# Graph attention reordered: jobs of the next graph spread over the heads, sums on VectorE, normalising on ScalarE

## The chip, the cores and the metric

One core of a Trainium2 chip runs the whole program. The metric is the device time of one execution in microseconds. Its engines are TensorE (PE), VectorE (DVE), ScalarE (ACT), GpSimd (POOL) and SyncE (SP), which here issues most DMAs. Each works through its own instructions in order, and they meet at semaphores.

## The reference

Four layers act on x (16 graphs, 512 nodes, 128 features), each on a layer norm of x with a residual: graph attention, a mixture of eight experts, a graph convolution, and a multi-head attention. Only the first is changed:

```python
feat_proj = (feats @ fc_w + fc_b).reshape(bs, n, 8, 128).transpose(0, 2, 1, 3)
q = feat_proj @ q_w + q_b
k = feat_proj @ k_w + k_b
logits = q + swapaxes(k, -1, -2)
masked = leaky_relu(logits + (1 - adj) * -1e9, 0.01)
attn = softmax(masked, axis=-1)
out = (attn @ feat_proj).transpose(0, 2, 1, 3).reshape(bs, n, 1024)
out = sigmoid(out @ fp_w + fp_b + feats)     # feats = layernorm(x)
x = x + out
```

## The kernel before

`gat_layer` (from L106) does this layer graph by graph, and `B` is 16. The output projection is folded into the value weights (`value_w`, L376), so each head gives 128 output features that only have to be summed. The unnormalised softmax weight of a query and a key is the maximum of a query part and a key part times the adjacency: VectorE computes it as four 128x512 operations per head (`weights`, L540, operation L543), from `q_row`, a row of query terms that SP spreads over all partitions through DRAM (`spread`, L227). TensorE's `attend` (L435, matmuls L443) multiplies weights by values into one of two pairs of PSUM banks; column 129 gives the denominator. `collect` runs on three engines: VectorE adds `lone` and inverts (L552, L554), ScalarE scales four blocks into `head_share` (L325), GpSimd adds them into `acc` (L266). `weight`, `head_share`, `value` and the PSUM pairs are double.

While graph b's eight heads are attended, the next graph is prepared, in pieces. `stage0` casts the adjacency on ScalarE (L286), and on VectorE computes the statistics (L494 to L500), waits for GpSimd's power (L260) and normalises (L505). `stage1` transposes the adjacency (L395) and the normalised features (L402), which ScalarE moves to SBUF (L292, L294). `stage2` has the query and key logits and the degrees on TensorE (L410 to L417), and VectorE takes the key maximum and the sum of features (L511 to L518). `stage3` spreads the maximum and the mean value (L423, L424), VectorE forms key differences and starts `acc` (L522 to L533), ScalarE computes exponentials (L298 to L307). `values` (L432) multiplies features with value weights, ScalarE scales the results (L316). The last head of a graph, tanh (L331) and the residual (L559, L561) are done in the turn of the next graph.

The order of all this is written out by hand in one `turn(b)` for each engine, which a hardware loop repeats for b = 1 to 14, with turns 0 and 15 outside. On TensorE stage1 is after head 0, stage2 after head 1, stage3 after head 2, the values ahead of heads 4 to 7. On VectorE `stage0(b + 1)` is behind `weights(b, 1)` and ahead of `collect(b, 0)`:

```python
for h in range(1, H + 1):
    ...
    if h < H:
        weights(b, h)
    ...
    if h == 1 and not last:
        stage0(b + 1)
    collect(b, h - 1)
```

## Time and profile before

| | us |
|---|---|
| median of 3 runs (2540.73 to 2551.7) | 2541.81 |
| profiled execution | 2546.61 |
| its span | 2545.0 |
| TensorE busy, whole span | 2138.5 |
| VectorE busy | 1673.7 |
| ScalarE busy | 1138.7 |
| GpSimd busy | 726.1 |
| VectorE, weights L543 x512, busy | 448.2 |
| TensorE, attend L443 x4096, busy | 503.6 |
| GpSimd, adds L266 x128, busy | 187.3 |

The span is one execution seen by the hardware profiler, on its only core. The graph attention is its first 818 us. Busy time of an engine says how much it works; what sets the time is found where one engine waits for another. A row of a timeline joins neighbouring instructions of one kind: start, length, engine, line, operation, output and inputs, count, and in brackets the idle time ahead of them and what ended it.

### The profile page before, as it was taken

The page shows a single profiled execution, that of the slowest core. Times are in us where ns is not written, and L with a number is a line of the kernel's source. Part 1 is how long each engine was busy: PE and PEld are TensorE (multiplying, and loading weights), DVE is VectorE, ACT ScalarE, POOL GpSimd, SP SyncE. Part 2 cuts the span into 40 slices and gives each one's busy share as a digit, 9 for nine tenths or more (in the row PEclk, how much of TensorE's full clock was granted, in tenths as well). Part 3 has the DMA queues.
Part 4 walks back from the last instruction along what each step waited for, and adds up shares of the span by engine and source line. Part 5 has one row for each costly group of instructions (what it writes and reads, how often), then busy time and mean ns, then how long its engine had stood idle before and what let it go on. Part 6 is the DMA issues. An engine that isn't in the chain of part 4 may idle for free. (4 is left out here: it accounts for less than half of the span.)

```text
span 2545.0 us, 45716 instructions
## 1 busy us (share of the span) xinstructions
PE 2138.5 (84%) x14131; PEld 1365.0 (54%) x14131; DVE 1673.7 (66%) x3981; ACT 1138.7 (45%) x2538; POOL 726.1 (29%) x637
## 2 busy tenths in 40 slices
PE   5998998899897519956569999999999999999983
PEld 3777777777776417743334444444444444444441
DVE  3787787787788730027755777767777776767762
ACT  3454455445443204424425555544455454545551
POOL 0222222222223561037500232323222222222223
PEclk8999999999999559976769999999999999999995
DMA  3122122122211113211011111101111110111100
GB/s 112 56 83 79 54 79 81 55 77 67 71 54 60 61 57 126 84 43 31 17 32 33 33 37 37 36 15 29 37 32 37 37 37 16 27 37 33 36 6 9
DMA packets 86128, 123.49 MB, mean 49 GB/s; under 512 B 22997, under 2 KB 47705, under 8 KB 85977
## 3 DMA queue, kind: packets, MB, share of 16 engines
q1 hardware_dynamic: 77656, 107.32, 14.7%
q0 software_dynamic: 5248, 13.64, 1.7%
q8 instruction: 92, 1.51, 0.3%
q10 hardware_dynamic: 3072, 0.53, 0.1%
q14 instruction: 60, 0.48, 0.1%
HBM read 70.32 MB, written 19.14 MB: 35 GB/s over the span
## 5 line engine op out<-in xcount | busy, mean ns | idle before, releaser
L1811 ACT ACTIVATE a_prob<-banks,exp_scale 128x512 f32<-128x512 f32 x640 | 429.3, 686 | 451.7 <-PE banks L1899 298.5
L2074 DVE TENSOR_REDUCE a_top<-banks 128x1 f32<-128x384 f32 (+3 forms) x704 | 416.3, 636 | 174.1 <-PE banks L1958 169.2
L443 PEld LDWEIGHTS banks<-value,weight 128*128 128x128 f32 x4096 | 493.4, 200 | 57.4 <-issue 49.1
L443 PE MATMUL banks<-value,weight 128*128 (+1 forms) x4096 | 503.6, 284 | 17.4 <-DVE weight L543 15.5
L543 DVE SCALAR_TENSOR_TENSOR weight<-q_row,k_steep,adjT 128x512 f32<-128x512 f32 x512 | 448.2, 935 | 14.1 <-issue 8.1
L266 POOL TENSOR_TENSOR acc<-acc,head_share 128x512 f32<-128x512 f32 x128 | 187.3, 1464 | 518.3 <-ACT head_share L325 515.5
L1899 PE MATMUL banks<-q,k 98*128 98x512 f16 x640 | 248.6, 390 | 27.1 <-issue 13.7
L1956 PE MATMUL banks<-k,q 96*128 96x512 f16 (+3 forms) x1024 | 256.6, 308 | 12.7 <-DMA k<-k_lo 4.8
L325 ACT ACTIVATE head_share<-banks,rden 128x128 f32<-128x128 f32 x512 | 145.1, 365 | 203.7 <-DVE rden L554 203.7
L1916 PE MATMUL banks<-a_prob,a_v 128*32 128x512 f32 x1280 | 185.9, 655 | 24.1 <-ACT a_prob L1811 22.4
L1779 POOL TENSOR_TENSOR r<-s,neg_half 128x16 f32<-128x16 f32 x32 | 93.0, 2905 | 374.2 <-DVE s L2026 374.2
L1920 PE MATMUL banks<-a_prob,ones 128*32 128x512 f32 x1280 | 177.3, 627 | 0.0
L1958 PE MATMUL banks<-mask_qk,ident_bf 128*128 128x128 bf16 (+2 forms) x704 | 175.5, 249 | 0.0
L1956 PEld LDWEIGHTS banks<-k,q 96*128 96x128 f16 x1024 | 90.1, 100 | 136.9 <-DVE a_top L2074 62.8
L1899 PEld LDWEIGHTS banks<-q,k 98*128 98x128 f16 x640 | 64.8, 102 | 176.6 <-issue 86.6
L316 ACT ACTIVATE value<-banks,k_flat 128x128 f32 (+1 forms) x512 | 140.1, 412 | 2.6 <-PE banks L432 2.6
L432 PE MATMUL banks<-value_w,room 128*128 128x512 f32 x256 | 123.1, 603 | 2.1 <-ACT q_relu L303 1.5
L1770 POOL TENSOR_TENSOR mixw<-tok,gl 128x512 f32<-128x512 f32 x64 | 68.7, 1093 | 153.4 <-DVE gl L2120 141.8
L1111 DVE TENSOR_TENSOR y<-banks,room 128x512 f32 (+3 forms) x24 | 14.5, 603 | 146.3 <-PE banks L1082 146.3
L1920 PEld LDWEIGHTS banks<-a_prob,ones 128*32 128x32 f32 x1280 | 44.1, 117 | 108.4 <-issue 108.4
L1289 PE MATMUL banks<-adjT,u_part 128*128 128x512 f16 x128 | 60.4, 561 | 49.0 <-DVE u_part L1334 49.0
L1902 PE MATMUL banks<-mask_kq,ident_bf 128*128 128x512 bf16 x256 | 101.3, 396 | 0.0
(306 smaller groups left out, 3273.4 us busy)
## 6 DMA issues: line engine op xcount, KB each, us to landing
q_row<-q_spread SPq DMA_DIRECT2D x128, 256.0 KB, 3.5
room<-in_adj_dram SPq DMA_DIRECT2D x16, 1024.0 KB, 5.7
q<-q_hi SPq DMA_DIRECT2D x128, 128.0 KB, 2.3
q<-q_lo SPq DMA_DIRECT2D x64, 128.0 KB, 2.3
expert_in<-zero SPq DMA_DIRECT2D x8, 640.0 KB, 6.3
rows<-expert_in SPq DMA_DIRECT2D x8, 640.0 KB, 4.0
expert_out<-y POOLq DMA_DIRECT2D x8, 640.0 KB, 3.2
x_all<-in_x_dram SPq DMA_DIRECT2D x16, 256.0 KB, 2.9
```

Source lines behind the costliest of these rows:

```text
L266: nc.gpsimd.tensor_tensor(acc[:, s], acc[:, s], share[:, h % 2], ALU.add).then_inc(acc_ready, 1)
L316: m = nc.scalar.activation(value[:, b % 2, jt, h, 0:D], bank_t[i][:, k * D:(k + 1) * D], ACT.Copy, scale=k_flat[:, jt, h:h + 1])
L325: m = nc.scalar.activation(share[:, h % 2, it, :], bank_o[h % 2][:, it // 2, it % 2, 0:D], ACT.Copy, scale=rden[:, h % 2, it:it + 1])
L443: m = nc.tensor.matmul(bank_o[h % 2][:, it // 2, it % 2, :], weight[:, h % 2, jt, it * P:(it + 1) * P], value[:, b % 2, jt, h, :], start=( ...
L543: m = nc.vector.scalar_tensor_tensor(out=weight[:, h % 2, jt, :], in0=q_row[:, h, :], scalar=k_steep[:, b % 2, jt, h:h + 1], in1=adjT[:, b ...
L1811: nc.scalar.activation(prob[:, prob_slot(par, g), n, :], score_bank(g, n), ACT.Exp, scale=exp_scale[:, 0:1]).then_inc(prob_ready, 1)
L1899: m = nc.tensor.matmul(score_bank(g, n), k1[0:SPAN + 2, par, n, k], q1[0:SPAN + 2, par, n, :, s], start=True, stop=(sc != tc))
L1916: nc.tensor.matmul(att_bank[d, :], vals[:, par, tc, d], prob[:, prob_slot(par, g), n, :], start=first, stop=last)
L1920: m = nc.tensor.matmul(den_bank[d, :], ones[:, 0:HD], prob[:, prob_slot(par, g), n, :], start=first, stop=last)
L1956: nc.tensor.matmul(blocks[:, i, :], q1[0:SPAN, par, n, e, sc * P:(sc + 1) * P], k1[0:SPAN, par, n, 0:width], start=(i == 0), stop=False)
L1958: m = nc.tensor.matmul(blocks[:, :, width - P:width], ident_bf[:], mask_qk[:].unsqueeze(1).broadcast_to([P, len(experts), P]), start=False ...
L2074: nc.vector.tensor_reduce(top[:, sc, n, experts[0]:experts[-1] + 1], ps[:, 0:width].rearrange("p (e k) -> p e k", e=len(experts)), AX, ALU ...
```

## The change

TensorE, next to the heads of graph b: the transpose of x of graph b + 1 comes after head 0 (`turn_x`), logits after head 1, the key maximum and the adjacency transposes after head 2 (`spread_max`, `turn_adj`), the degrees after head 3, the values ahead of heads 4 to 7 as before. The query logits go to rows 32 to 39 of the bank of the key logits, no longer to a bank of the values. The sum of features comes from the accumulator output of ScalarE's copy of xnT, and its spread is a broadcast operand of the matmul.

VectorE computes the statistics two graphs ahead, in head 5's place, and does not normalise: GpSimd gives `rstd` and a shift, and ScalarE normalises at the start of the turn. VectorE sums the heads (`add`), ScalarE finishes the sigmoid. Ahead of the loop, graph 0's adjacency and statistics come before the weights are waited for, and ScalarE moves the value weights out of PSUM. The cast of the next adjacency stands behind head 0's share on ScalarE. The column of the values that gives the denominator is written by a third Exp on ScalarE instead of a copy on VectorE.

```diff
                 pool.wait_ge(var_ready, b + 1)
-                nc.gpsimd.tensor_tensor(rstd[:], mv[:, :, 1], neg_half[:, 0:T], ALU.pow).then_inc(rstd_ready, 1)
-
-            def collect(b, h, s):
-                pool.wait_ge(head_used, b * H + h + 1)
-                if h == 0:
-                    pool.wait_ge(small_used, b + 1)
-                nc.gpsimd.tensor_tensor(acc[:, s], acc[:, s], share[:, h % 2], ALU.add).then_inc(acc_ready, 1)
-                pool.wait_ge(acc_ready, b * H + h + 1)
+                if later(b):
+                    pool.wait_ge(xn_ready, b)
+                nc.gpsimd.tensor_tensor(neg_mean[:], mv[:, :, 0], neg_one[:], ALU.mult)
+                chain.link(nc.gpsimd.tensor_tensor(rstd[:], mv[:, :, 1], neg_half[:, 0:T], ALU.pow))
+                nc.gpsimd.tensor_tensor(shift[:], neg_mean[:], rstd[:], ALU.mult).then_inc(rstd_ready, 1)
 
             prepare(0)
...
+            start = chain.k
+            with pool.Fori(1, B) as b:
+                chain.turn(start, b - 1, 1)
+                prepare(b)
 
...
-            def stage0(b):
+            def cast(b):
                 act.wait_ge(in_ready, (b + 1) * 32)
                 if later(b):
                     act.wait_ge(adjT_pe, b * 2)
-                nc.scalar.activation(adj_bf[:], adj_in[:], ACT.Copy).then_inc(adj_cast, 1)
-
-            def stage1(b):
+                nc.scalar.activation(adj_bf[:], adj_in, ACT.Copy).then_inc(adj_cast, 1)
+
+            def normalise(b):
+                act.wait_ge(rstd_ready, b + 1)
+                if later(b):
+                    act.wait_ge(xnT_pe, b)
+                    act.wait_ge(small_used, b)
+                for it in range(T):
+                    m = nc.scalar.activation(xn[:, it, :], x_all[:, b * T + it, :], ACT.Identity, scale=rstd[:, it:it + 1],
+                                             bias=shift[:, it:it + 1])
+                m.then_inc(xn_ready, 1)
+
+            def move_x(b):
+                act.wait_ge(xnT_pe, b + 1)
+                if later(b):
+                    act.wait_ge(kmax_pe, b)
+                nc.scalar.activation(xnT, bank_t[0][:, :], ACT.Copy, accum_out=xsum[:, 0:1]).then_inc(xnT_ready, 1)
+
+            def move_adj(b):
                 for i in range(2):
                     act.wait_ge(adjT_pe, b * 2 + i + 1)
                     src = bank_t[i][:, :].bitcast(BF16).rearrange("p (t n) -> p t n", t=2)
                     nc.scalar.activation(adjT[:, b, 2 * i:2 * i + 2, :], src, ACT.Copy).then_inc(adjT_ready, 1)
-                act.wait_ge(xnT_pe, b + 1)
-                nc.scalar.activation(xnT[:], bank_t[0][:, :], ACT.Copy).then_inc(xnT_ready, 1)
-
-            def stage3(b):
+
...
             def finish(b):
+
                 act.wait_ge(acc_ready, (b + 1) * H)
-                nc.scalar.activation(sig[:], acc[:, b % 2], ACT.Tanh, scale=0.5).then_inc(tanh_ready, 1)
+                if later(b):
+                    act.wait_ge(x1_ready, b)
+                nc.scalar.activation(sig, acc[:, b % 2], ACT.Tanh, scale=0.5).then_inc(tanh_ready, 1)
+                act.wait_ge(tanh_ready, b + 1)
+                nc.scalar.activation(sig, sig, ACT.Identity, scale=0.5, bias=half[:, 0:1]).then_inc(sig_ready, 1)
 
             def turn(b):
-                last = isinstance(b, int) and b == B - 1
-                if not last:
-                    stage0(b + 1)
+                more = is_before(b, B - 1)
+                if more:
+                    normalise(b + 1)
                 if later(b):
                     collect(b - 1, H - 1)
-                if not last:
-                    stage1(b + 1)
+                if more:
+                    move_x(b + 1)
                 collect(b, 0)
+                if more:
+                    cast(b + 1)
+                collect(b, 1)
                 if later(b):
                     finish(b - 1)
-                collect(b, 1)
-                if not last:
-                    stage3(b + 1)
+                collect(b, 2)
+                if more:
+                    keys(b + 1)
                     queries(b + 1)
-                collect(b, 2)
+                    move_adj(b + 1)
                 for h in range(3, H - 1):
                     collect(b, h)
-                    if not last:
+                    if more:
                         values(b + 1, h - 3)
 
-            stage0(0)
-            stage1(0)
-            stage3(0)
+            cast(0)
+            move_adj(0)
+            normalise(0)
+            move_x(0)
+            act.wait_ge(pe_w, 3)
+            for i in range(2):
+                nc.scalar.activation(value_w[:, 4 * i:4 * i + 4, :], psum[6 + i][:, :].rearrange("p (h d) -> p h d", h=4),
+                                     ACT.Copy).then_inc(value_w_ready, 1)
+            keys(0)
             queries(0)
...
+            def turn_x(b):
                 pe.wait_ge(xn_ready, b + 1)
-                pe.wait_ge(adjT_ready, b * 2 + 1)
+                if later(b):
+                    pe.wait_ge(value_ready, b * T * 2)
+                else:
+                    pe.wait_ge(adjT_ready, 2)
...
-            def stage2(b):
+            def logits(b):
                 pe.wait_ge(xnT_ready, b + 1)
-                pe.wait_ge(adjT_ready, b * 2 + 2)
                 if later(b):
                     pe.wait_ge(small_used, b)
...
+                nc.tensor.matmul(bank_k[0:H, :], head_qk[:, :, 1], xnT, start=True, stop=True)
+                nc.tensor.matmul(bank_k[q_rows, :], head_qk[:, :, 0], xnT, start=True, stop=True)
                 for jt in range(T):
...
+                m.then_inc(logit_pe, 1)
+
+            def spread_max(b):
+                pe.wait_ge(kdiag_ready, b + 1)
+                nc.tensor.matmul(kmax_ps, ones[0:H, :], kmax_diag[:], start=True, stop=True)
+                nc.tensor.matmul(mean_ps, xsum[:, 0:1].broadcast_to([P, P]), mean_w[:], start=True, stop=True).then_inc(kmax_pe, 1)
+
+            def degrees(b):
+                pe.wait_ge(adjT_ready, b * 2 + 2)
+                pe.wait_ge(kd_ready, b + 1)
...
             def values(b, jt):
-                if jt == 0:
-                    pe.wait_ge(q_relu_ready, b + 1)
                 for i in range(2):
                     if jt > 0:
                         pe.wait_ge(value_ready, (b * T + jt - 1) * 2 + i + 1)
+                    else:
+                        pe.wait_ge(adjT_ready, b * 2 + i + 1)
                     nc.tensor.matmul(bank_t[i][:, :], xnT[:, jt * P:(jt + 1) * P], value_w[:, 4 * i:4 * i + 4, :],
                                      start=True, stop=True).then_inc(value_pe, 1)
 
...
+            pe.wait_ge(const_ready, 3)
+            turn_adj(0)
+            pe.wait_ge(w_in, 8 * 16)
+            for h in range(H):
+                m = nc.tensor.transpose(psum[4 + h // 4][:, (h % 4) * D:(h % 4 + 1) * D], fc_w[:, h, :], ident[:])
+            m.then_inc(pe_w, 1)
+            turn_x(0)
+            pe.wait_ge(w_done, 1)
...
+            m.then_inc(pe_w, 1)
+            pe.wait_ge(w_done, 2)
+            logits(0)
+            pe.wait_ge(w_done, 3)
+            spread_max(0)
+            degrees(0)
+            pe.wait_ge(value_w_ready, 2)
             for jt in range(T):
                 values(0, jt)
 
             def turn(b):
                 for h in range(H):
-                    if h >= 4:
+                    more = is_before(b, B - 1)
+                    if h >= 4 and more:
                         values(b + 1, h - 4)
                     attend(b, h)
-                    if h == 0:
-                        stage1(b + 1)
-                    if h == 1:
-                        stage2(b + 1)
-                    if h == 2:
-                        stage3(b + 1)
+                    if h == 0 and more:
+                        turn_x(b + 1)
+                    if h == 1 and more:
+                        logits(b + 1)
+                    if h == 2 and more:
+                        spread_max(b + 1)
+                        turn_adj(b + 1)
+                    if h == 3 and more:
+                        degrees(b + 1)
 
             turn(0)
             with pe.Fori(1, B - 1) as b:
                 turn(b)
-            for h in range(H):
-                attend(B - 1, h)
+            turn(B - 1)
 
...
+            def statistics(b):
                 dve.wait_ge(in_ready, (b + 1) * 32)
+                if later(b):
+                    dve.wait_ge(rstd_ready, b)
...
-                dve.wait_ge(rstd_ready, b + 1)
-                if later(b):
-                    dve.wait_ge(xnT_pe, b)
-                for it in range(T):
-                    m = nc.vector.tensor_scalar(xn[:, it, :], x_all[:, b * T + it, :], mv[:, it, 0:1],
-                                                rstd[:, it:it + 1], ALU.subtract, ALU.mult)
-                m.then_inc(xn_ready, 1)
-
-            def stage2(b):
-                dve.wait_ge(k_pe, b + 1)
-                nc.vector.tensor_copy(deg[:, bass.ds(b * T, T)], deg_ps)
-                nc.vector.tensor_scalar(lone[:, b % 2, :], deg_ps, 0.0, None, ALU.is_equal)
-                nc.vector.tensor_reduce(kmax[:], bank_k[0:H, :], AX, ALU.max)
-                chain.link(nc.vector.tensor_reduce(xsum[:], xnT[:], AX, ALU.add))
+
+            def key_max(b):
+                dve.wait_ge(logit_pe, b + 1)
+                chain.link(nc.vector.tensor_reduce(kmax[:], bank_k[0:H, :], AX, ALU.max))
                 if later(b):
                     dve.wait_ge(kmax_pe, b)
...
+                nc.vector.tensor_scalar(kmax_diag[:], ident[0:H, 0:H], kmax[:, 0:1], None, ALU.mult).then_inc(kdiag_ready, 1)
+
+            def key_gap(b):
                 dve.wait_ge(kmax_pe, b + 1)
                 chain.link(nc.vector.tensor_copy(kmax_all[:], kmax_ps))
                 if later(b):
                     dve.wait_ge(kexp_ready, b)
-                if later(b):
                     dve.wait_ge(q_relu_ready, b)
                 nc.vector.tensor_tensor(kd[:], k_tok, kmax_all[:].unsqueeze(1).broadcast_to([P, T, H]), ALU.subtract)
...
+                nc.vector.tensor_tensor(relu_b[q_rows], kmax[:], logit_b[:], ALU.add).then_inc(kd_ready, 1)
+
+            def begin_sum(b):
+                dve.wait_ge(deg_pe, b + 1)
+                nc.vector.tensor_copy(deg[:, bass.ds(b * T, T)], deg_ps)
+                nc.vector.tensor_scalar(lone[:, b % 2, :], deg_ps, 0.0, None, ALU.is_equal)
                 if later(b - 1):
                     dve.wait_ge(tanh_ready, b - 1)
-                chain.link(nc.vector.tensor_tensor(acc[:, b % 2], xn[:], out_b[:].unsqueeze(1).broadcast_to([P, T, D]), ALU.add))
+                chain.link(nc.vector.tensor_tensor(acc[:, b % 2], xn, out_b[:].unsqueeze(1).broadcast_to([P, T, D]), ALU.add))
                 for it in range(T):
                     m = nc.vector.scalar_tensor_tensor(out=acc[:, b % 2, it, :], in0=mean_ps,
                                                        scalar=lone[:, b % 2, it:it + 1], in1=acc[:, b % 2, it, :],
                                                        op0=ALU.mult, op1=ALU.add)
                 m.then_inc(small_used, 1)
-                dve.wait_ge(kexp_ready, b + 1)
-                nc.vector.tensor_copy(value[:, b % 2, :, :, D], k_flat[:])
 
...
+            def add(b, h):
+                dve.wait_ge(head_used, b * H + h + 1)
+                if h == 0:
+                    dve.wait_ge(small_used, b + 1)
+                else:
+                    dve.wait_ge(acc_ready, b * H + h)
+                nc.vector.tensor_tensor(acc[:, b % 2], acc[:, b % 2], share[:, h % 2], ALU.add).then_inc(acc_ready, 1)
+
             def leave(b):
-
-                dve.wait_ge(tanh_ready, b + 1)
-                chain.link(nc.vector.tensor_scalar(sig[:], sig[:], 0.5, 0.5, ALU.mult, ALU.add))
+                dve.wait_ge(sig_ready, b + 1)
                 xb = x_all[:, bass.ds(b * T, T), :]
-                nc.vector.tensor_tensor(xb, xb, sig[:], ALU.add).then_inc(x1_ready, 1)
+                nc.vector.tensor_tensor(xb, xb, sig, ALU.add).then_inc(x1_ready, 1)
 
             def turn(b):
-
-                for h in range(1, H + 1):
-                    last = isinstance(b, int) and b == B - 1
-                    if h < H:
-                        weights(b, h)
-                    elif not last:
+                more = is_before(b, B - 1)
+                for h in range(H):
+                    if h == 3 and more:
+                        key_gap(b + 1)
+                    if h < H - 1:
+                        weights(b, h + 1)
+                    elif more:
                         weights(b + 1, 0)
-                    if h == 1 and not last:
-                        stage0(b + 1)
-                    collect(b, h - 1)
-                    if h == 2 and not last:
-                        stage2(b + 1)
-                    if h == 3 and not last:
-                        stage3(b + 1)
-                    if h == 4 and later(b):
+                    if h > 0:
+                        add(b, h - 1)
+                    elif later(b):
+                        add(b - 1, H - 1)
+                    if h == 2 and more:
+                        key_max(b + 1)
+                    if h == 3 and later(b):
                         leave(b - 1)
-
...
+                    if h == 4 and more:
+                        begin_sum(b + 1)
+                    if h == 5 and is_before(b, B - 2):
+                        statistics(b + 2)
+                    collect(b, h)
+
+            statistics(0)
+            dve.wait_ge(w_in, 8 * 16)
+            dve.wait_ge(const_ready, 3)
...
+            dve.wait_ge(value_w_ready, 2)
+            chain.link(nc.vector.tensor_tensor(out_b[:], psum[5][:, 0:D], fp_b[:], ALU.add))
+            chain.link(nc.vector.tensor_reduce(mean_w[:], value_w[:].rearrange("p h o -> p o h"), AX, ALU.add))
+            nc.vector.tensor_scalar(mean_w[:], mean_w[:], 1.0 / N, None, ALU.mult).then_inc(w_done, 1)
+            key_max(0)
+            key_gap(0)
+            begin_sum(0)
             weights(0, 0)
+            statistics(1)
             turn(0)
...
```

## Rows read from the trace of the kernel before

**Rows 1.** busy time by stretch, with granted clock and DMA share

```profile
140.00:200.00 60.00, 54.89 (x418) 47.51 (x418) 46.03 (x92) 31.05 (x96) 15.45 (x12) 0.97 0.21 70
```

**Rows 2.** waits between engines, stretch 99.3 to 779.6: total, times, longest

```profile
PE banks L402 <- DVE room L505: 57.0, 14, 4.2
```

**Rows 3.** timeline of TensorE in a middle turn: start, length, idle before

```profile
447.96 1.11 PE L402 MATMUL banks<-ident,room 128*128 128x128 f32 x4 [4.08 <-DVE room L505]
...
448.86 4.63 PE L443 MATMUL banks<-value,weight 128*128 x32
...
456.70 3.83 PE L443 MATMUL banks<-value,weight 128*128 x32
...
460.77 0.49 PE L424 MATMUL banks<-mean_w,xsum_rep 128*128 128x128 f32 x2
...
490.82 1.06 PE L395 MATMUL banks<-ident_bf,adj_bf 128*128 128x128 bf16 x16
```

**Rows 4.** busy time by stretch, inside that turn

```profile
448.00:450.00 2.00, 2.00 (x10) 2.00 (x11) 2.00 (x4) 0.90 (x3) 0.00 (x0) 0.50 0.00 0
...
476.00:482.00 6.00, 6.00 (x45) 5.04 (x44) 4.78 (x8) 3.42 (x13) 1.27 (x1) 1.00 0.17 44
```

**Rows 5.** timeline of TensorE, first turn

```profile
56.14 3.81 PE L443 MATMUL banks<-value,weight 128*128 128x129 f32 x32 [1.32 <-ACT value L316]
...
61.60 0.63 PE L402 MATMUL banks<-ident,room 128*128 128x128 f32 x4 [0.76 <-ACT adjT L292]
...
73.60 3.84 PE L443 MATMUL banks<-value,weight 128*128 128x129 f32 x32 [0.18 <-DVE weight L543]
...
79.72 3.84 PE L443 MATMUL banks<-value,weight 128*128 128x129 f32 x32 [0.56 <-DVE weight L543]
...
95.69 7.31 PE L443 MATMUL banks<-value,weight 128*128 128x129 f32 x64
```

**Rows 6.** timeline of TensorE, last turn

```profile
776.04 7.31 PE L443 MATMUL banks<-value,weight 128*128 x64
...
808.94 3.84 PE L443 MATMUL banks<-value,weight 128*128 128x129 f32 x32 [0.18 <-DVE weight L543]
```

**Rows 7.** timeline of VectorE in the middle turn

```profile
458.73 2.72 DVE L543 SCALAR_TENSOR_TENSOR weight<-q_row,k_steep,adjT 128x512 f32<-128x512 f32 x4
...
461.99 0.67 DVE L531 TENSOR_TENSOR acc<-room,out_b 128x512 f32 x1
...
463.83 3.74 DVE L543 SCALAR_TENSOR_TENSOR weight<-q_row,k_steep,adjT 128x512 f32<-128x512 f32 x4
```

**Rows 8.** timeline of GpSimd, ahead of the first turn and in the middle turn

```profile
30.24 1.04 POOL L260 TENSOR_TENSOR rstd<-mv,neg_half 128x4 f32<-128x4 f32 x1 [28.00 <-DVE mv L500]
...
464.86 1.50 POOL L266 TENSOR_TENSOR acc<-acc,head_share 128x512 f32<-128x512 f32 x1 [8.45 <-ACT head_share L325]
```

**Rows 9.** timeline of ScalarE in the middle turn

```profile
462.10 0.23 ACT L298 ACTIVATE k_flat<-kd 128x32 f32<-128x32 f32 x1 [7.03 <-DVE relu_b L528]
...
463.69 1.09 ACT L325 ACTIVATE head_share<-banks,rden 128x128 f32<-128x128 f32 x4
...
491.56 1.94 ACT L292 ACTIVATE adjT<-banks 128x1024 bf16 x2 [2.49 <-PE banks L395]
```

**Rows 10.** one line, Identity with scale and bias, min/median/max ns

```profile
L1241 ACT ACTIVATE u<-x_all,g_shift,g_scale x64: 478/479/496, 1139.8 to 1270.2; 128x128 f32<-128x128 f32 x64
```

**Rows 11.** timeline of VectorE ahead of the first turn

```profile
24.90 0.69 DVE L483 COPY value_w<-banks 128x512 f32<-128x512 f32 x1 [7.37 <-PE banks L384]
...
26.62 1.87 DVE L488 TENSOR_REDUCE mean_w<-value_w 128x128 f32<-128x1024 f32 x1
...
39.27 0.16 DVE L511 COPY deg<-banks 128x4 f32<-128x4 f32 x1 [6.84 <-PE banks L417]
...
42.83 0.14 DVE L528 TENSOR_TENSOR relu_b<-kmax,logit_b 8x1 f32<-8x1 f32 x1
```

**Rows 12.** timeline of ScalarE ahead of the first turn

```profile
46.15 1.14 ACT L316 ACTIVATE value<-banks,k_flat 128x128 f32<-128x128 f32 x4 [1.57 <-PE banks L432]
```

More of the change, by code:

```diff
@@ L207, in gat_layer, with is_before @@
     x_in = t["x"].rearrange("b (t p) d -> b p t d", p=P)
+    def is_before(b, last):
+        return not isinstance(b, int) or b < last
     with nc.Block() as block:
@@ L593, in _ @@
                 assert chain.k == turns_links, chain.k
-            chain.turn(start, B - 2, turns_links)
+            chain.turn(start, B - 3, turns_links)
+            turn(B - 2)
             turn(B - 1)
+            add(B - 1, H - 1)
             leave(B - 1)
```

127 lines of the change are left out of this document (49 added, 78 removed).

## The prediction

> **What bounds the kernel now.** The change touches only the first stage, the graph attention, so that stage is read alone. The busy time by stretch [rows 1] shows TensorE busy for 54.89 of 60 us, VectorE for 46, ScalarE for 31, GpSimd for 15: no other engine is near full, so the time is TensorE's work plus its pauses. The waits [rows 2] name the pause: over the 14 looped turns TensorE stands 57.0 us, 4.1 us in each, ahead of the transpose of the normalised features (L402), which waits for VectorE's L505. VectorE gets to these statistics only behind a head's four weight operations, then waits for GpSimd's power, then normalises.
>
> The timeline of one turn [rows 3] shows the pause and what it drags along. L402 starts at 447.96 after 4.08 us of idling; the next head's 32 matmuls take 4.63 us where two heads take 7.31 [rows 5], so 3.65 each. The stretch table [rows 4] tells why: in 448 to 450 TensorE's granted clock is 0.50, which is the 1.2 GHz level, while in 476 to 482, busy throughout, it is 1.00. So the wait costs a second time, 1.0 us here. In other turns it is more: head 0's first matmul of graph 1 is at 95.69 + 3.6 = 99.3 [rows 5] and of graph 15 at 776.04 + 3.6 = 779.6 [rows 6], 680.3 us for 14 turns, 48.6 each.
>
> How long a turn is without that pause is seen in turn 0, whose statistics and cast were ready early. It runs from 56.14 to 99.3, 43.15 us, with idle times of 0.76, 0.18 and 0.56 [rows 5]. 43.15 - 1.50 = 41.65 us is TensorE's own work for a graph, at full clock.
>
> **The change, part by part: a looped turn.** I call E0 the end of head 0's matmuls on TensorE, E7 that of head 7. TensorE issues the same matmuls in another order: x transpose after head 0, logits after 1, key maximum and adjacency transposes after 2, degrees after 3, and the values ahead of 4 to 7. From the rows: E0 - E7 = 3.65; E1 - E0 = 0.90 (447.96 to 448.86 [rows 3]) + 3.65 = 4.55; E2 - E1: before, logits and degrees took from 453.49 to 456.70, of it some 0.5 degrees, so 2.7 + 3.65 = 6.35; E3 - E2: 0.80 for the key maximum (from 460.46, the end of head 2, to 461.26), 1.0 for the adjacency [rows 3], 3.65: 5.4; a head with values takes 15.97 / 3 = 5.3 (79.72 to 95.69 [rows 5]); E4 - E3 has the degrees on top, 5.9. The sum is 41.75. The question is only whether some partner is late in one of these eight intervals.
>
> VectorE. A head's weights take 2.72 us where GpSimd is idle and 3.74 where it adds (458.73 and 463.83 [rows 7], GpSimd's add at 464.86 [rows 8]). The eight adds leave GpSimd, so I take 2.72 throughout; in return VectorE adds itself, 128x512 f32, 0.67 a piece as L531 [rows 7], some 0.6 of it beside no neighbour. Collecting the denominators is two tiny operations, 0.35. That is 3.65 per head. Extra in the intervals: key maximum in the third, one 512-wide reduction and a tiny operation, 0.9; in the fourth the key gap, three tiny ones, 0.45, behind a wait for the key maximum (0.80 after E2), and one 128x512 addition for the graph that leaves, 0.65; in the fifth acc's beginning, 461.99 to 463.83 [rows 7] without the small copy at its end and with two others, 2.0; in the sixth the statistics of the graph after next, which took from 28.7, the end of mean_w, to 30.2, the power's start, 1.5 [rows 8, 11]. Against TensorE: 3.65 of 3.65, 3.65 of 4.55, 4.55 of 6.35, 5.2 of 5.4, 5.65 of 5.9, 5.15 of 5.3, 3.65 of 5.3 twice: 35.1 of 41.75, and in no interval longer. What must be in time is weights(h+1), 3.1 us after E(h-1), and TensorE wants them 4.5 at the earliest: the small waits on L543 go too. The normalising (L505) and sigmoid's scaling leave VectorE.
>
> The new waits on VectorE: add(h-1) waits for ScalarE's share (head h-1's end + 0.44 + 1.14, about 1.6; VectorE comes at 3.1), ahead of collect(h) and so of weights(h+2); add is behind weights(h+1), so it holds nothing up. key_max waits for logits ready 2.7 after E1, where VectorE comes at 3.7. These are hidden; unhidden each costs its lateness.
>
> ScalarE. Gone: nothing; new: normalising, four Identity operations with scale and bias, 0.48 each [rows 10], at most 1.9, and a second sigmoid step 0.65, a third Exp of 0.23. Normalising of the next graph comes behind the last values, which end 3.9 after E6, while x's transpose is wanted at E0, 9.0 after E6: slack 3.2. This is what takes the 4.1 us wait away. Late next is the adjacency: key gap is ready at E2 + 1.25; ScalarE is in head 2's share until E2 + 1.44; Exp twice, Relu and Exp took 462.10 to 463.69 [rows 9], plus 0.15 for the third Exp, 3.2; both adjacency copies 1.94 (491.56, [rows 9]): adjT stands at E2 + 5.15, and TensorE comes to the degrees at 5.4. Slack 0.25, the smallest. The accumulating output on the move of xnT has no row: between 0 and another pass of the 0.6 us copy; I take 0.2, as the nearest ScalarE operations of a few elements take that (k_flat 0.23 [rows 9]), with 3 us of room ahead of the logits. Below nothing it can't be in itself; it frees 0.6 of VectorE's reduction, not on the path.
>
> GpSimd and SP. GpSimd keeps the power, 1.04 [rows 8], and gains two 128x4 multiplications, at most the power's price each, so at most 3.1 us a graph, for a value needed 5 us later. SP's load of the next but one graph now waits for a cast that comes after head 0's share instead of ahead of it; the load is then issued near E0 + 5, and its first user, statistics at E4 (E0 + 22), is far. The broadcasts behind it on SP wait for q_exp at E2 + 2.7, later than the load. Both hidden; if the load were late by more than 15 us TensorE would pay the rest.
>
> The Trainium skill ("SBUF — State Buffer", section "SBUF: two separate sides") says that VectorE and GpSimd take one shared port pair by an exclusive lock, held for a whole instruction. By that GpSimd's three small operations, which VectorE idled through before, now each block a weight operation: up to 1.5 us per graph. The trace agrees in kind (2.72 to 3.74 with the add beside it). The sum stays, as the interval after the statistics has 1.65 us to spare.
>
> So a turn is 41.75, call it 41.7 between the two counts. Fifteen of them (0 to 14) make 625.5 against 779.6 - 56.14 = 723.5: **98 us gained**.
>
> **Ahead of the loop.** Before, set-up products are ready at 24.90, mean_w at 28.75, and then graph 0's adjacency, statistics, x and logits run one after another, so that VectorE starts on them at 39.27 [rows 11]. After, adjacency and statistics run during the 14 us wait for weights, x's transpose between the set-up matmuls. These still end near 24.9. ScalarE's copies of the value weights (two of 0.6, 26.1), bias and mean_w (2.4 as before) give 28.5, and logits are done by then. From the logits to the key gap was 39.27 to 42.97, 3.7 us, of which 0.9 (degrees, x sum and its spread) is no more there: 31.3. Gain 11.7. Then Exp to head 0: 42.97 to 56.14, of which 1.57 was ScalarE waiting for the first values [rows 12], now issued during the queries: about 1.3 less. **Gain 13.** Bounds: 9, if the half clock reaches further into it, to 15.
>
> **Last turn and tail.** Heads 0 to 7 of graph 15 took 779.6 to 812.8 [rows 6], 33.2 us, as weights at 3.7 and a collect make 4.1 per head. Now 3.65 per head: 29.3. **Gain 3.9**; if the weights stay at 3.74 VectorE has 4.7 per head and 4 us are lost instead. The tail (share, add, tanh, scale, add) swaps GpSimd's 1.26 for 0.67 and adds about as much on ScalarE: 0.
>
> **The sum.** 98 + 13 + 4 = 115 us. The profiled execution has a span of 2545.0 and 2546.6 with what lies around; less 115 it is 2431.6. The median of the runs shown is 2541.8, 4.8 lower, giving 2427. The difference may be clock chance in the very pauses that go, so I forecast **2429**. Its own range is 2418 to 2441.
>
> **The rivals.** (a) The adjacency chain becomes the wait: its slack is 0.25, and it is made of six handovers on two engines. If each is 0.2 us worse or ScalarE reaches head 2's share late, TensorE waits 1 us at the degrees, 15 in all: 2444; up to 2 us, 2459. For: the smallest slack; against: all durations are rows. Chance 0.13. (b) VectorE becomes the bound: the weights stay at 3.74 because their stretch comes from something other than GpSimd's adds. Then intervals are 4.7, 4.7, 5.6, 6.2, 6.7, 6.2, 4.7, 4.7 = 43.5, so 1.8 more in 15 turns and 8 in the last: 2464. For it speaks only that just one middle row was laid beside an add; against it 458.73, where q_row's transfer is absent too. Chance 0.07. (c) The other side: the clock. Chance 0.03. (d) The change doesn't do what it says: the new order puts normalising behind a wait I missed, TensorE stops about 4 us as before, and only the ends gain: 2525. Chance 0.03.
>
> The forecast keeps 0.74. The range reaches through (a) and most of (b): 2416 to 2462. Faster by over 0.5% (12.7 us, about what a measurement can tell) are the forecast, (a), (b) and (d): 0.95; same 0.02; slower 0.03.
>
> **What would show it.** L402's wait gone and the next head at 3.65; turns 41.7 apart; granted clock 0.98 or more over the stage; L543 near 0.70 each with nothing at 1.8; head 0 at 43. I am wrong if TensorE has a wait over 0.5 us per turn, which (a) puts on the degrees (ScalarE adjT), (b) on L543 or its successor.

## The result

The changed kernel takes 2463.31 us (median of 4 runs, 2459.68 to 2466.07) against 2544.11 before (4 runs): ratio 0.968, with a 95% interval of 0.965 to 0.971. It is 81 us faster where 115 were forecast, and its time lies 1.3 us outside the stated range. The profiled execution has a span of 2458.0, 87 us less than before, so between the two profiles 28 of the forecast 115 us are missing.

The starts of the turns tell where they are. Head 0 of graph 0 starts at 43.01, where 43 was forecast: 13.1 us gained. Head 0 of graph 15 starts at 691.72 + 3.6 = 695.3, where 43.0 + 625.5 = 668.5 was forecast: the fifteen turns gained 71 us instead of 98. The last turn takes 29.1 (29.3 forecast), 4.1 gained, and what follows the last head is 1.4 us longer than before. TensorE's timeline of the changed kernel (start, length, idle before):

```profile
43.01 3.81 PE L469 MATMUL banks<-value,weight 128*128 128x129 f32 x32 [1.33 <-ACT value L336]
...
61.79 0.55 PE L448 MATMUL banks<-ones_h,adjT 128*128 128x1 f16 x16
62.20 1.96 PE L458 MATMUL banks<-value_w,room 128*128 128x512 f32 x4
64.00 3.73 PE L469 MATMUL banks<-value,weight 128*128 128x129 f32 x32
...
407.86 2.08 PE L448 MATMUL banks<-ones_h,adjT 128*128 128x1 f16 x16 [0.24 <-ACT adjT L314]
409.87 3.12 PE L458 MATMUL banks<-value_w,room 128*128 128x512 f32 x4
412.78 4.32 PE L469 MATMUL banks<-value,weight 128*128 x32
...
436.38 0.60 PE L423 MATMUL banks<-ident,room 128*128 128x128 f32 x4
436.95 3.83 PE L469 MATMUL banks<-value,weight 128*128 x32
...
691.72 32.65 PE L469 MATMUL banks<-value,weight 128*128 x288
```

What was to go has gone. Where [rows 1] had TensorE busy for 54.89 of 60 us, the same stretch of the changed kernel (busy time of the five engines, then the granted clock) has 59.51, though at a clock of 0.94:

```profile
140.00:200.00 60.00, 59.51 (x431) 49.57 (x431) 45.53 (x107) 35.77 (x108) 1.86 (x3) 0.94 0.26 84
```

In the timeline x's transpose (L423, at 436.38) has no wait ahead of it, where [rows 3] shows 4.08 us, and the head behind it takes its full-clock 3.8. New is the place behind head 3. The 16 matmuls of the degrees (L448) take 2.08 us in a looped turn and 0.55 in turn 0, which stands outside the loop; behind them the values (L458) take 3.12 instead of 1.9, and the head 4.32 instead of 3.7. Busy time by stretch, with the granted clock after the five engines:

```profile
408.00:410.00 2.00, 2.00 (x17) 1.54 (x17) 2.00 (x5) 1.14 (x4) 0.00 (x0) 1.00 0.42 110
410.00:414.00 4.00, 4.00 (x10) 2.25 (x11) 3.18 (x10) 2.02 (x8) 0.00 (x0) 0.57 0.90 318
```

While the degrees run, the clock is still 1.00, so they are not slow by the clock. Behind them it averages 0.57 over 4 us, that is mostly at its 1.2 GHz level. Starts of L423 are 40.36 us apart for turn 0, 42.22 and twice 42.39 for three looped turns, and 44.0 to 44.4 for ten: a looped turn pays about 2 us for the degrees and the short wait ahead of them and, in most, 1.7 more for the clock.

The wait for the degrees itself is small, and VectorE's weights are all of one length: the first fence is from the waits in the stretch 100 to 640 (total, times, longest), the second from the source view of L571 (shortest, median and longest, in ns).

```profile
PE banks L448 <- ACT adjT L314: 3.2, 13, 0.2
```

```profile
L571 DVE SCALAR_TENSOR_TENSOR weight<-q_row,k_steep,adjT x512: 721/747/753, 37.1 to 719.6; 128x512 f32<-128x512 f32 x171
```

### The profile page after: what moved, and what is told of

Read it like the earlier page. It is cut to its first block, busy times and chain, and to the rows that moved or that the text cites. A ratio compares the mean times of both kernels' runs of the same rounds, so it can differ in the third digit from the quotient of the medians.

```text
span 2458.0 us, 45846 instructions
## 1 busy us (share of the span) xinstructions
PE 2126.1 (86%) x14067; PEld 1360.2 (55%) x14131; DVE 1618.5 (66%) x3979; ACT 1186.7 (48%) x2652; POOL 552.1 (22%) x543
## 4 chain that ended last, share of the span: by engine, by line
PE 37%; issue 5%; DVE 5%; ACT 2%; POOL 2%; ACTq 1%; POOLq 0%; DVEq 0%
PE banks L1972 7%; PE banks L1976 6%; PE banks L1955 5%; PE banks L2012 4%; PE banks L1997 3%; DVE a_top L2130 3%; PE banks L2035 2%; PE banks L2040 2%; PE banks L1958 2%; ACTq L1901 1%; PE banks L2029 1%; PE banks L2014 1%; ACT a_prob L1867 1%; PE banks L2054 1%; PE banks L1994 1%
## 5 line engine op out<-in xcount | busy, mean ns | idle before, releaser
L469 PEld LDWEIGHTS banks<-value,weight 128*128 128x128 f32 x4096 | 478.8, 195 | 39.6 <-issue 39.4
L469 PE MATMUL banks<-value,weight 128*128 (+1 forms) x4096 | 484.9, 278 | 1.7 <-ACT value L336 1.3
L571 DVE SCALAR_TENSOR_TENSOR weight<-q_row,k_steep,adjT 128x512 f32<-128x512 f32 x512 | 350.2, 746 | 15.6 <-issue 10.8
L458 PE MATMUL banks<-value_w,room 128*128 128x512 f32 x256 | 137.0, 661 | 0.3
L580 DVE TENSOR_TENSOR den<-banks,lone 128x4 f32<-128x4 f32 x128 | 20.5, 161 | 123.5 <-PE banks L469 123.5
```

The costliest lines, as they stand in the source:

```text
L458: nc.tensor.matmul(bank_t[i][:, :], xnT[:, jt * P:(jt + 1) * P], value_w[:, 4 * i:4 * i + 4, :], start=True, stop=True).then_inc(value_pe, 1)
L469: m = nc.tensor.matmul(bank_o[h % 2][:, it // 2, it % 2, :], weight[:, h % 2, jt, it * P:(it + 1) * P], value[:, b % 2, jt, h, :], start=( ...
L571: m = nc.vector.scalar_tensor_tensor(out=weight[:, h % 2, jt, :], in0=q_row[:, h, :], scalar=k_steep[:, b % 2, jt, h:h + 1], in1=adjT[:, b ...
```

## Why the degrees are slow: the sequencer held at a wait

The degrees read `adjT[:, b, jt, ...]`, whose address depends on the loop's b. Their line has three kinds of records; the source view of the 16 in one turn (shortest/median/longest ns, first and last start), first of the changed kernel:

```profile
L448 PEldq FUSED_REGOPS  x16: 46/46/46, 407.8 to 409.7; - x16
L448 PEld LDWEIGHTS banks<-ones_h,adjT x16: 95/96/96, 407.9 to 409.8; 128*128 x16
```

and of the kernel before:

```profile
L417 PEldq FUSED_REGOPS  x16: 46/46/46, 452.7 to 456.3; - x16
L417 PEld LDWEIGHTS banks<-ones_h,adjT x16: 95/96/181, 456.0 to 456.5; 128*128 x16
```

A register operation goes ahead of every weight load. Before, they began 3.3 us ahead of the first load, as nothing held TensorE's sequencer (the part that reads its instructions ahead of the array) between logits and degrees, and the loads ran some 30 ns apart. After, the sequencer stands at the wait for adjT until 407.8 and only then starts on the register operations, one ahead of each load, 130 ns apart. Two experiments let it run ahead, each in its own way, and one takes the register operations out.

**The degrees behind a piece of static work.**

```diff
                     if h >= 4 and more:
                         values(b + 1, h - 4)
+                    if h == 4 and more:
+                        degrees(b + 1)
                     attend(b, h)
...
-                    if h == 3 and more:
-                        degrees(b + 1)
```

> The changed kernel with one move: the degrees' 16 matmuls are issued behind the first values product instead of ahead of it. In the changed kernel's looped turns the degrees take 2.1 us (0.55 in turn 0 and in the kernel before), behind a 0.24 us wait for ScalarE's adjT, and in 12 of 14 turns the granted clock is 0.50 for some 3 us right behind them. Theory A (the sequencer is held at the wait and then pays a register operation ahead of each of the 16 matmuls, whose address depends on the graph; if it can run ahead, they are hidden): degrees near 0.6 us, no low clock behind them, turns 40.6 to 40.9 apart instead of 43.5, total near 2420. Rival B (the degrees are slow because VectorE and ScalarE work beside them): still 2.1 us and turns near 43.5, total near 2463.

Measured: 2424.49 us, ratio 0.952 (0.949 to 0.956). Turns are 41.0 apart. The register operations now run from 434.0 while the values are multiplied, the loads only from 434.9:

```profile
435.33 0.89 PE L448 MATMUL banks<-ones_h,adjT 128*128 128x1 f16 x16
436.39 3.83 PE L469 MATMUL banks<-value,weight 128*128 x32 [0.18 <-issue]
```

The degrees take 0.89 instead of 2.08 us, and the granted clock over 100 to 640 is 1.00: the register operations are hidden for the larger part. (Counted turn by turn, the changed kernel's low clock is in 11 of its 14 looped turns, not 12.) VectorE forms weights beside them as before (434.12 to 436.86), but the degrees stand at another place in the turn, so this run alone does not rule out a neighbour; the next one keeps the place.

**TensorE's loop written out.**

```diff
-            with pe.Fori(1, B - 1) as b:
-                turn(b)
-            turn(B - 1)
+            for b in range(1, B):
+                turn(b)
```

> The changed kernel with TensorE's loop over graphs 1 to 14 written out, so that no address on TensorE depends on a register; order, waits and neighbours are the same. Theory A: degrees 0.55 us in every turn, the 0.24 us wait stays, no low clock, turns near 40.7, total near 2421. Rival B: degrees stay at 2.1 us, total near 2463. A third outcome: fetching the longer program costs TensorE pauses, then turns vary.

Measured: 2412.43 us, ratio 0.948 (0.944 to 0.951), turns 40.6 apart. In the middle turn the degrees wait as before and then take their 0.55 us:

```profile
430.05 0.55 PE L448 MATMUL banks<-ones_h,adjT 128*128 128x1 f16 x16 [0.16 <-ACT adjT L314]
```

Same order, same kind of wait, same neighbours, and without register operations the 1.5 us and the low clock (1.00 over 100 to 640) are gone. By the two ratios it is 51 us faster than the changed kernel, by an edit that changes no arithmetic of any engine. The edit takes the register operations from all of TensorE's stage, the heads' matmuls too; that those of the degrees are what counts is shown by the next run, which keeps the loop.

**The adjacency earlier, so that nothing is waited for.**

```diff
                     if h == 1 and more:
                         logits(b + 1)
+                        turn_adj(b + 1)
                     if h == 2 and more:
                         spread_max(b + 1)
-                        turn_adj(b + 1)
...
                     finish(b - 1)
+                if more:
+                    move_adj(b + 1)
                 collect(b, 2)
                 if more:
                     keys(b + 1)
                     queries(b + 1)
-                    move_adj(b + 1)
```

> The changed kernel, its loops kept, with the adjacency transposes behind the logits (after head 1) and ScalarE's copies of them behind the sigmoid, ahead of head 2's share. adjT then stands about 4.9 us after the end of head 1, some 6 us ahead of the degrees, which stay where they are. Theory A (only the held sequencer makes the degrees slow): no wait at the degrees, 0.55 to 0.9 us for them, no low clock; turns near 40.5, total 2408 to 2415. Rival B (the register operations cost 130 ns a matmul wherever they are): 2.1 us as in the changed kernel, only the 0.24 us wait gone, total near 2460.

Measured: 2415.58 us, ratio 0.947 (0.943 to 0.950). Turns are 40.25 apart, the shortest with a loop, and over 100 to 640 the clock is 1.00:

```profile
467.63 0.54 PE L449 MATMUL banks<-ones_h,adjT 128*128 128x1 f16 x16
```

```profile
100.00:640.00 540.00, 539.70 (x4346) 470.40 (x4345) 454.99 (x1062) 349.32 (x1073) 21.26 (x39) 1.00 0.26 83
```

The degrees' register operations start at 465.9, 1.6 us ahead of the first load. TensorE is busy for 539.70 of 540 us: the stage is TensorE's work and nothing else. With the loop written out on top:

> The same with TensorE's loop written out as well. If the sequencer's head start in adj_early hides the register operations in full, this adds nothing (within 2 us of it, turns 40.4); if it hides them in part, as in deg_behind_values (degrees 0.89 and a pause of 0.18 behind), it is 4 to 8 us faster, near 2406.

Measured: 2414.23 us, ratio 0.947 (0.944 to 0.949), turns 40.2. It adds nothing that can be told from adj_early, so no cost of the register operations is left behind the sequencer's head start. The version that beats both kernels without a longer program is adj_early, 5.3% below the kernel before.

## What lowers the clock behind them

In deg_wide the degrees stand where the change put them, but stream 128 columns each. The bank had to be another for that, `bank_k`, with a wait until ScalarE has read the query logits out of it, so a control (deg_thin_same_bank) keeps that bank and that wait, and the one column.

```diff
-    deg_ps = bank_s[:, 64:64 + T]
+    deg_wide = bank_k[:, :].rearrange("p (t c) -> p t c", t=T)
+    deg_ps = deg_wide[:, :, 0]
...
+                pe.wait_ge(q_relu_ready, b + 1)
...
-                        m = nc.tensor.matmul(deg_ps[:, it:it + 1], adjT[:, b, jt, it * P:(it + 1) * P],
-                                             ones_h[:], start=(jt == 0), stop=(jt == T - 1))
+                        m = nc.tensor.matmul(deg_wide[:, it, :], adjT[:, b, jt, it * P:(it + 1) * P],
+                                             ones_h[:, 0:1].broadcast_to([P, P]), start=(jt == 0), stop=(jt == T - 1))
```

> The changed kernel with the degrees in the same place, but each of the 16 matmuls has 128 columns of ones instead of one, into the bank of the key logits (free by then). Disputed is what lowers the clock behind them. Theory C1 (the nearly empty 2 us of one-column matmuls): the degrees still take about 2.1 us, as they are issued one by one, but the clock stays at 1.00: turns near 42.3, total near 2440. Rival C2 (any slow issuing, or something else in the new order): low clock as before, turns 43.5 to 44, total near 2463.

> A control for deg_wide: the same bank, the same added wait, but one column per matmul as in the changed kernel. Theory C1 (the columns hold the clock up): low clock behind the degrees is back, turns mostly near 44.1, total near 2463, some 20 us above deg_wide. Rival (the other bank or the added wait did it): clock stays at 1.00, turns 42.4, total near 2442.

> deg_wide once more, on the same chip as its control. Theory C1: turns 42.4, clock 1.00, total near 2442, 15 to 25 us below deg_thin_same_bank. Rival (the bank): the two agree within 3 us.

Measured: deg_wide 2442.36 us (ratio 0.959, 0.955 to 0.963); control 2458.33 (0.966, 0.962 to 0.971); deg_wide again, on the control's chip, 2447.77 (0.961, 0.957 to 0.964). The difference on one chip is 10.6 us, less than the 15 to 25 expected, and the intervals of the ratios overlap, so the totals alone do not settle it. The traces do. From the first head to the last transpose of x, deg_wide_again takes 49.06 to 644.82, 595.8 us, and the control 47.43 to 659.41, 612.0: 16.2 us. Behind turn 0, deg_wide's turns are all 42.2 to 42.7 apart, the control's 44.0 to 44.4 in 10 of 13 and 42.2 to 42.4 in three. In deg_wide the degrees take as long, and the clock stays; here are the degrees in the timeline and the four us behind them in the busy time by stretch, deg_wide first:

```profile
446.87 2.15 PE L450 MATMUL banks<-ones_h,adjT 128*128 128x128 f16 x16 [0.24 <-ACT adjT L315]
```

```profile
448.00:452.00 4.00, 4.00 (x24) 2.82 (x24) 3.96 (x11) 2.07 (x9) 0.00 (x0) 1.00 0.82 277
```

```profile
324.12 2.10 PE L450 MATMUL banks<-ones_h,adjT 128*128 128x1 f16 x16 [0.24 <-ACT adjT L315]
```

```profile
326.00:330.00 4.00, 4.00 (x10) 1.98 (x11) 3.43 (x10) 1.40 (x5) 0.00 (x0) 0.57 0.96 303
```

So 2 us of one-column matmuls, which the profile books as busy, can cost the clock as the 4.08 us of idling in [rows 3, 4] did, and streaming columns through the same slots keeps it. The low clock spares three turns of fourteen, 1, 5 and 11 in the changed kernel, 1, 4 and 10 in the control, and there is an order in it: in turns 6 to 10 of the changed kernel the values behind the degrees take 3.67, 3.43, 3.12, 2.79 and 2.49 us and the head behind them 3.75, 4.02, 4.32, 4.63 and 4.92. So from turn to turn some 0.3 us of the low clock's cost moves from the values to the head, until a turn is spared. What this keeps step with is left open.

## Where the 81 us come from, and VectorE's new work

**Statistics two graphs ahead, alone, in the kernel before.**

```diff
                     if h == 1 and not last:
-                        stage0(b + 1)
+                        normalise(b + 1)
                     collect(b, h - 1)
...
+                    if h == 6 and (not isinstance(b, int) or b < B - 2):
+                        statistics(b + 2)
```

with GpSimd's power for graph b + 2 ahead of its add of head 7.

> The kernel before with one part of the change alone: the layer norm's statistics two graphs ahead, at head 6, and GpSimd's power ahead of its last add; VectorE still normalises, in the place where it did statistics and normalising. Theory: the wait of L402 shrinks from 4.1 to about 1.3 us per turn (1.5 of statistics and 1.2 of power go, normalising 1.1 behind weights 3.7 stays), and the clock no longer falls behind it: turns 44.8 instead of 48.6, total near 2487. Rival: GpSimd's power now waits behind its adds and VectorE stands for it, so the wait stays above 3 us and the clock still falls: total above 2520.

Measured: 2482.79 us, ratio 0.973 (0.969 to 0.978), turns 44.1 apart (44.8 expected). The wait is 1.45 us, where 1.3 was worked out, and the head behind it is at full clock:

```profile
457.24 0.65 PE L403 MATMUL banks<-ident,room 128*128 128x128 f32 x4 [1.45 <-DVE room L508]
457.73 3.74 PE L444 MATMUL banks<-value,weight 128*128 x32
```

This one move gives 66 us against the kernel before in its own measurement, of the 81 of the whole change. Its turns are as long as most of the changed kernel's (44.0 to 44.4). So in the loop the rest of the new order gave little, as the degrees took back what it saved: from graph 1's transpose of x to graph 15's this kernel takes 616.0 us and the changed one 608.4. What the whole change has on top is mostly at the two ends, 13 us at the start and 4 in the last turn.

**The logits' rows, alone, in the kernel before.** Query logits go to rows 32 to 39 of `bank_k`, everything else stays but for one wait, until ScalarE has read the last ones:

```diff
-                nc.tensor.matmul(bank_t[1][0:H, :], head_qk[:, :, 0], xnT[:], start=True, stop=True)
+                nc.tensor.matmul(bank_k[q_rows, :], head_qk[:, :, 0], xnT[:], start=True, stop=True)
```

> The kernel before with one part of the change alone: the query logits go to rows 32 to 39 of the bank of the key logits. In the traces of the changed kernel the two logit products (each two passes, 0.43 us) start within 10 ns of one another, where before they came one after the other, 1.8 us for both. Theory: different output rows let them run at once, which is worth 0.85 to 0.95 us a turn: total 2544 - 14 = 2530 (or some us less, as the low clock behind the wait ends a little later anyway). Rival: the overlap is a trait of the new order or of the trace, or TensorE's gain only lengthens another wait: total unchanged, 2540 to 2550.

Measured: 2534.61 us against 2550.51 in the same call, ratio 0.994 (0.992 to 0.996): a small gain, clear of 1 by its interval, and turns 47.7 apart instead of 48.6 on average. The two products start within 10 ns:

```profile
447.34 0.60 PE L413 MATMUL banks<-room,head_qk 128*8 128x512 f32 x1
447.35 0.60 PE L414 MATMUL banks<-room,head_qk 128*8 128x512 f32 x1
447.78 0.59 PE L413 MATMUL banks<-room,head_qk 128*8 128x512 f32 x1
447.78 0.59 PE L414 MATMUL banks<-room,head_qk 128*8 128x512 f32 x1
```

Both take 0.97 us up to the next matmul, where one after the other they took 1.8. The Trainium skill ("TensorE: Matmul & The Clock Gate", section "Part 3: Packing small matmuls — row/col tiling") says that matmuls which fill only a part of the array can run at once when they are placed on different 32-wide tiles; the trace agrees, as these use 8 columns of the array each, at outputs 0 and 32.

**The adds back on GpSimd.** The changed kernel, but GpSimd adds the heads as before, with its operations for the layer norm of graph b + 2 ahead of head 6's addition, and VectorE's `add` is gone.

```diff
-                    if h > 0:
-                        add(b, h - 1)
-                    elif later(b):
-                        add(b - 1, H - 1)
```

> The changed kernel with one part undone: GpSimd adds the heads again, VectorE does not. Theory (GpSimd's adds stretch VectorE's weights by 1.0 us a head, VectorE's own add costs 0.6): L543's operations go from 0.75 to 0.93 us on average, VectorE has 4.1 us per head instead of 3.65; in the looped turns TensorE's other work hides it but for the intervals of heads 0 and 1, at most 1 us a turn; the last turn goes from 29.1 to 33 us. Total 2463 + 4 to + 15 = 2467 to 2478. Rival (VectorE is fully hidden and the stretch has another cause): weights stay at 0.75 and the total at 2463, or below, as eight adds leave VectorE.

Measured: 2474.89 us, ratio 0.971 (0.967 to 0.974). The weights go from 0.746 to 0.996 us on average (0.93 expected), single ones to 1.837, and in the stretch 100 to 640 TensorE waits for them 12 times, 10.8 us in all, as here behind x's transpose:

```profile
L586 DVE SCALAR_TENSOR_TENSOR weight<-q_row,k_steep,adjT 128x512 f32<-128x512 f32 x512 | 479.1, 996 | 14.2 <-issue 9.5 <-DMA q_row<-q_spread 4.2
```

```profile
L586 DVE SCALAR_TENSOR_TENSOR weight<-q_row,k_steep,adjT x512: 720/747/1837, 39.8 to 732.0; 128x512 f32<-128x512 f32 x171
```

```profile
444.19 3.83 PE L484 MATMUL banks<-value,weight 128*128 x32 [0.89 <-DVE weight L586]
```

GpSimd's adds cost VectorE 0.25 us in each of 512 weight operations, 128 us, where its own 128 adds of 0.68 us cost 87. Most of either is hidden. The median is 11.6 us above the changed kernel's, within the 4 to 15 expected, but the intervals of the two ratios overlap. The traces have it at 0.5 us a turn (44.2 on average instead of 43.7) and 3.3 us in the last turn (32.4 instead of 29.1), some 10 us in all.

## Why the prediction was wrong, point by point

**The step that failed is TensorE's own work in a turn**, 41.7 us, taken as "the same matmuls in another order". Fifteen turns took 652.3 us (43.01 to 695.3), 43.5 each, 27 us more than the 625.5 of the sum. Three things were wrong in it, and one of them hid part of the others. The logits were overcounted: they now run at once, 0.85 us less, and an undisturbed turn is 40.36 (turn 0); some 0.4 of the difference to 41.65 lies in the joints between groups and was not resolved. The degrees cost 1.55 us more, which no rival had: I had taken their 0.5 from a place where the sequencer runs ahead, and moved them behind a wait that it stands at. And the low clock, which I thought gone with the idling, came back behind them at 1.7 us in most turns. In all that is 15 turns of 1.3 us less, some 20, against 14 of 2.0 (the degrees, the wait ahead of them, and a little that looped turns have over turn 0) and 11 of 1.7 more, some 47. The two leave the 27 us. That the time lies only 1.3 us outside the range is luck of that kind.

The signs named ahead only half caught it. L402's wait is gone, but turns are 43.5 apart, not 41.7, and the clock over the turns is 0.97, not 0.98 or more. No wait of TensorE reached the 0.5 us that was to show an error: a sign set by the length of a wait does not see what a wait of 0.24 us sets off.

**Rival (a)** named the right place and priced it wrongly. The adjacency chain ended 0.3 us later than worked out: ScalarE's copies ran from 405.78 to 407.72, or E2 + 5.4, and TensorE waited 0.24 us instead of having 0.25 to spare. The rival priced the wait by its length, 1 to 2 us for as much lateness; in fact 0.24 us of waiting brings 1.5 of slow issuing and then 1.7 of low clock, as what stands behind it is a run of short instructions with register operations.

**Rival (b)** has the measured total, 2464, which the range stopped 2 us short of, by chance: no weight operation was longer than 0.753 us, VectorE waited for TensorE 61 times in the stretch 100 to 640, and the last turn took 29.1 us, not 37. **Rival (c)**, a clock lowered by sustained work, did not happen: adj_early holds 1.00 at 539.7 us busy of 540. **Rival (d)**, a wait that stays, did not either. Under (c) the prediction reads a clock of 1.00 through changes of banks with small pauses from [rows 4], but that stretch holds no pause at all. The kernel before does show it in 461 to 472, with pauses of 0.33 and 0.57 us:

```profile
461.00:472.00 11.00, 10.11 (x72) 8.38 (x72) 10.70 (x24) 5.77 (x20) 3.21 (x2) 1.00 0.38 119
```

**Right by the traces:** the 4.1 us wait and the low clock behind it gone; the last turn; the tail at 0 (from the last head's end to the last addition 4.4 us, 4.8 before); VectorE's adds at 0.68. The accumulating output costs a separate instruction of 0.19 us (0.2 was taken). The load, now behind a later cast, was not waited for in the stretch 100 to 640.

**The start** came out at 43.01, but in part by luck. In the profiles of the eight other runs with the new order, in which TensorE's set-up of graph 0 is the same but for the degrees of deg_wide and its control, head 0 starts at 44.5 to 49.1: at 46.4 in deg_behind_values, 45.8 in pe_unrolled. In seven of them the set-up matmuls of two columns (L482 here) take nearly twice as long, though the granted clock reads 1.00 in both kinds; why is left open. The changed kernel first, deg_behind_values second, each with its row for 18 to 24:

```profile
17.89 2.01 PE L482 MATMUL banks<-qk_w,weight 128*128 128x2 f32 x16 [0.53 <-DVE weight L628]
```

```profile
18.00:24.00 6.00, 6.00 (x52) 5.66 (x54) 0.29 (x2) 0.26 (x2) 0.00 (x0) 1.00 0.01 3
```

```profile
17.22 3.57 PE L482 MATMUL banks<-qk_w,weight 128*128 128x2 f32 x16 [0.53 <-DVE weight L628]
```

```profile
18.00:24.00 6.00, 6.00 (x30) 5.96 (x30) 0.29 (x2) 0.00 (x0) 0.00 (x0) 1.00 0.00 0
```

**The port rule.** The Trainium skill ("SBUF — State Buffer", section "SBUF: two separate sides") has GpSimd and VectorE exclude one another for a whole instruction. For 128x512 adds the traces agree in kind (pool_adds: weights of up to 1.837 us, 0.996 on average; without the adds 0.753 at most, 0.746 on average). For GpSimd's 128x4 operations they don't as far as VectorE goes, and the up to 1.5 us a graph that the prediction feared did not come: VectorE's weights at 422.75 take the undisturbed 2.74, beside the power (422.44 to 423.45) and the shift, and it is the shift that is long, 0.70 us where the product ahead takes 0.20.

```profile
422.29 0.20 POOL L276 TENSOR_TENSOR neg_mean<-mv,neg_one 128x4 f32<-128x4 f32 x1 [42.11 <-DVE mv L535]
422.44 1.01 POOL L277 TENSOR_TENSOR rstd<-mv,neg_half 128x4 f32<-128x4 f32 x1
423.53 0.70 POOL L278 TENSOR_TENSOR shift<-neg_mean,rstd 128x4 f32<-128x4 f32 x1
```

```profile
422.75 2.74 DVE L571 SCALAR_TENSOR_TENSOR weight<-q_row,k_steep,adjT 128x512 f32<-128x512 f32 x4
```

## What to carry to other kernels

When instructions are moved behind a wait, don't carry over their duration: ask whether the engine's sequencer had run ahead of them, and look in the source view for register operations and where they start. In a hardware loop, put a semaphore wait ahead of long instructions with fixed addresses, and a run of short ones with computed addresses where nothing is waited for; here a wait of 0.24 us in each of 14 turns cost about 50 us in all. And a TensorE that is busy with nearly empty matmuls can lose its clock like an idle one, so the granted clock is to be read behind them too. Last, add up the errors of a forecast with their signs: here one of 20 us hid part of one of 47.

## What was not expected of the hardware

- A matmul whose weights' address is computed from a loop register is issued every 130 ns when its register operation (46 ns) comes just ahead of it, and every 30 ns or so when the operations had a head start.
- 16 matmuls of one column in 2.1 us, booked as busy, were followed by a granted clock of 0.57 to 0.66 over 4 us in 11 of 14 turns; of 128 columns in 2.15 us, by 1.00 in all 14.
- Two 8-row products to output rows 0 and 32 started 10 ns apart and took 0.97 us together, where one after the other took 1.8.
